# Vision tower with experts: runs of the second weights, idle products of TensorE, and the read-back of the choices

### What is the reference?

```python
h = einsum('bnf,df->bnd', patchify(x), W) + b + pos_emb            # 576 x 768 @ 768 x 192
# attention one: 3 heads of 64, scores times gamma**distance, softmax, group norm over each head
h = h + group_norm(softmax(q @ k.T / 8 * decay) @ v) @ Wo.T
# experts one: top 1 of 8, relu, 192 -> 768 -> 192
h = h + p * (relu(ln(h) @ wi[e]) @ wo[e])
# attention two: 12 heads of 16, a relative term q @ rel_emb[clip(i - j)]
h = h + softmax((q @ k.T + q_rel) * scale) @ v @ Wo + bo
# experts two: top 2 of 4 groups, top 2 of 8 experts in each: 4 choices of 32 a token, gelu
h = h + sum over choices of comb * (gelu(ln(h) @ W1[e] + b1[e]) @ W2[e] + b2[e])
```

### What was edited?

Four things change.

- The second weights of an expert, 768 rows of 192 numbers, are laid out in SBUF with row 384 b + 3 p + m on partition p, where it was 128 c + p. Three rows that follow each other in DRAM lie on one partition, so a run has 2,304 bytes and not 768. The transposes of the hidden rows take every third column to match.
- In attention two one idle product stands ahead of the turning of the exponentials, where there were two, and none ahead of the product with the values, where there was one.
- Nine idle products come ahead of the embedding. The zeros are written by VectorE first of all, and no longer by GpSimd ninth; the counts that others wait for go down by one.
- The rows of a choice lie at 5 p + t in DRAM for every p, where those of p of 64 and more lay at 320 + 4 (p - 64) + t. So each choice is read back by one transfer of 640 rows, where there were two of 320 and 256, and added by one instruction over 960 columns, where there were two of 768 and 192. Rows of the last tile's empty half are read and added too, and go nowhere.

```diff
-WARM_TURN, WARM_CONTEXT = 2, 1
+WARM_TURN, WARM_CONTEXT = 1, 0
+WARM_EMBED = 9
...
 def home(p):
-    return np.where(p < LAST, NT * p, NT * LAST + (NT - 1) * (p - LAST))
+    return NT * p
...
         def load_part(eng, l, k):
-            at = k * NP
-            eng.dma_start(parts[0:LAST, k], part_dram[l][at:at + NT * LAST].rearrange("(p t) n -> p t n", t=NT)).then_inc(s_parts[k], 16)
-            eng.dma_start(parts[LAST:, k, 0:NT - 1], part_dram[l][at + NT * LAST:at + TOK].rearrange("(p t) n -> p t n", t=NT - 1)).then_inc(s_parts[k], 16)
+            eng.dma_start(parts[:, k], part_dram[l][k * NP:(k + 1) * NP].rearrange("(p t) n -> p t n", t=NT)).then_inc(s_parts[k], 16)
...
             def own_w2(l):
                 for b in range(4):
-                    sp.dma_start(w2[:, b], W2d[l][LIST[b]].rearrange("(c p) m -> p c m", p=128)).then_inc(s_w2[l][b // 2], 16)
+                    sp.dma_start(w2[:, b].rearrange("p (b m) n -> p b (m n)", m=3), W2d[l][LIST[b]].rearrange("(b p m) n -> p b (m n)", p=128, m=3)).then_inc(s_w2[l][b // 2], 16)
...
                 def load_w2(q, s, e, cond):
-                    sp.dma_start(w2[:, q], W2d[l][bass.ds(e, 1)].rearrange("e (c p) m -> p (e c) m", p=128), cond=cond).then_inc(s_w2[l][s], 16)
+                    sp.dma_start(w2[:, q].rearrange("p (b m) n -> p b (m n)", m=3), W2d[l][bass.ds(e, 1)].rearrange("e (b p m) n -> p (e b) (m n)", p=128, m=3), cond=cond).then_inc(s_w2[l][s], 16)
...
-                    zero_bf[:],
...
+            dve.memset(zero_bf[:], 0.0).then_inc(s_blankbf, 1)
             dve.memset(ahead_of[:], 0.0)
...
-                whole = slice(0, NT - 1)
                 for k in range(CHOICES[l]):
-                    dve.wait_ge(s_parts[k], 64 if l and k == 0 else 32)
-                    dve.tensor_tensor(h[:, whole, :], parts[:, k, whole, :], h[:, whole, :], ALU.add)
-                    step(dve.tensor_tensor(h[0:LAST, NT - 1, :], parts[0:LAST, k, NT - 1, :], h[0:LAST, NT - 1, :], ALU.add))
+                    dve.wait_ge(s_parts[k], 32 if l and k == 0 else 16)
+                    step(dve.tensor_tensor(h[:], parts[:, k], h[:], ALU.add))
...
                 def turn_hidden(j):
-                            ins = pe.transpose(ps[:, 2 + b, 128 * m:128 * m + 128], act_rows[:, 384 * b + 128 * m:384 * b + 128 * m + 128], ident)
+                            ins = pe.transpose(ps[:, 2 + b, 128 * m:128 * m + 128], view(act_rows[:, 0:1], [[3, 128]], 384 * b + m), ident)
...
+            pe.wait_ge(s_blankbf, 1)
+            keep_warm(5, WARM_EMBED)
             pe.wait_ge(s_pad, 2)
             pe.wait_ge(s_step, 1)
             for k in range(KF):
```

More of the change, by code:

```diff
@@ L316, in vit_tower @@
         s_gp = sem("group_sums_in_psum")
+        s_blankbf = sem("zero_operand_written")
         s_gc = sem("centred")
@@ L515, in _ @@
             sp.dma_start(bo[:], A["L1_attn_bo"].partition_broadcast(128)).then_inc(s_attw[1], 16)
-            sp.wait_ge(s_pad, 11)
+            sp.wait_ge(s_pad, 10)
             for l in range(2):
@@ L569, in _ @@
                     pool.wait_ge(s_pad, n)
-                pool.memset(pad, NOWHERE if n == 10 else 0.0).then_inc(s_pad, 1)
-            pool.wait_ge(s_pad, 11)
+                pool.memset(pad, NOWHERE if n == 9 else 0.0).then_inc(s_pad, 1)
+            pool.wait_ge(s_pad, 10)
             pool.wait_ge(s_posld, 48)
@@ L648, in _ @@
             pool.memset(vblk[:], 0.0).then_inc(s_pad, 1)
-            pool.wait_ge(s_pad, 18)
+            pool.wait_ge(s_pad, 17)
             pool.tensor_copy(view(vblk[:, 0:1], [[VB, NI], [16, 4], [1, 3]], D),
@@ L765, in experts @@
                     act.activation(pick[1][:, 0:NT, :], gated[:, 0:NT, :], ACT.Exp).then_inc(s_re, 1)
-                    act.wait_ge(s_pad, 17)
+                    act.wait_ge(s_pad, 16)
                     store_tags()
@@ L1120, in experts @@
             def experts(l):
-                dve.wait_ge(s_pad, 17)
+                dve.wait_ge(s_pad, 16)
                 route(l)
@@ L1471, in experts @@
                 ne = E[l]
-                pe.wait_ge(s_pad, 17)
+                pe.wait_ge(s_pad, 16)
                 keep_warm(3, WARM_RANKS[l])
@@ L1618, in _ @@
             pe.wait_ge(s_gam, 32)
-            pe.wait_ge(s_pad, 9)
+            pe.wait_ge(s_pad, 8)
             norm(0)
```

### Where does the old version spend its time?

One profiled execution on the slowest core, in us unless ns is written; L12 is line 12 of the kernel. 1 busy time (PEld: TensorE's weight loads), 2 busy tenths in 40 slices (PEclk: granted clock), 3 DMA queues, 4 the chain that ended last, 5 costly groups with the idle time before them and its releaser, 6 DMA issues.

```text
span 403.3 us, 8976 instructions
## 1 busy us (share of the span) xinstructions
PE 365.3 (91%) x2890; PEld 237.9 (59%) x2890; DVE 189.0 (47%) x660; ACT 133.9 (33%) x301; POOL 95.5 (24%) x115
## 2 busy tenths in 40 slices
PE   4989799179999989999885899999999999999996
PEld 4866555025666756456643366666666666666664
DVE  5316475633334251777677543343334333433456
ACT  1045413003333324643422043343334334333420
POOL 5300300023233020700011142333233223323300
PEclk9999998559999999999986599999999999999999
DMA  8713996206449314894710055885796895996995
GB/s 260 203 53 76 255 263 230 88 21 159 132 101 241 110 39 132 229 225 126 175 45 18 27 152 147 231 240 160 199 234 197 223 251 162 246 269 172 249 271 139
DMA packets 64803, 68.04 MB, mean 169 GB/s; under 512 B 17997, under 2 KB 53423, under 8 KB 64652
## 3 DMA queue, kind: packets, MB, share of 16 engines
q1 hardware_dynamic: 59052, 58.22, 54.5%
q0 software_dynamic: 3312, 6.68, 5.9%
q10 hardware_dynamic: 2416, 2.85, 2.2%
HBM read 108.86 MB, written 10.33 MB: 296 GB/s over the span
## 4 chain that ended last, share of the span: by engine, by line
PE 72%; DVE 10%; DMA 9%; issue 2%; ACT 2%; POOL 1%; DVEq 1%; SPq 1%; ACTq 1%; POOLq 0%
PE ps L1265 61%; PE ps L1533 5%; DMA xg<-rows,idx 3%; PE ps L1513 3%; DMA w<-in_L_ffn_W 2%; DMA early<-parts 2%; DMA parts<-yw,into 2%; PE ps L1298 1%; PE ps L1383 1%; ACT xT L691 1%; PE ps L1422 1%; DVEq L367 1%; POOL rel L570 1%; ACTq L685 1%; DVE ctxr L954 1%
## 5 line engine op out<-in xcount | busy, mean ns | idle before, releaser
L1265 PE MATMUL ps<-kblk,xgT 96*64 96x384 f32 (+1 forms) x576 | 104.7, 506 | 1.3 <-issue 0.8
L1265 PE MATMUL ps<-w,hid 128*64 128x192 f32 x864 | 76.9, 326 | 1.2 <-ACT hid L790 0.9
L1265 PEld LDWEIGHTS ps<-w,hid 128*64 128x64 f32 x864 | 61.8, 137 | 21.0 <-issue 12.4
L1265 PEld LDWEIGHTS ps<-kblk,xgT 96*64 96x64 f32 (+1 forms) x576 | 39.4, 140 | 44.4 <-issue 42.3
L785 ACT ACTIVATE act_rows<-ps 128x384 f32<-128x384 f32 x72 | 35.4, 491 | 70.4 <-PE ps L1265 70.4
L621 POOL DMA_INDIRECT parts<-yw,into x31 | 31.6, 1019 | 110.1 <-DVE idx L1139 99.4
L1132 DVE TENSOR_TENSOR sel<-pos,table 128x320 bf16 x80 | 36.3, 494 | 39.9 <-issue 39.9
L614 POOL DMA_INDIRECT xg<-rows,idx x38 | 38.0, 1000 | 48.3 <-DVE idx L1139 38.4
L1265 PE MATMUL ps<-zero_bf 128*128 128x512 bf16 x159 | 45.0, 423 | 0.6 <-issue 0.6
L779 ACT ACTIVATE xgT<-ps 96x256 f32<-96x256 f32 x36 | 13.7, 380 | 83.8 <-PE ps L1513 83.8
L1180 DVE CAST into<-hold 128x1 uint32<-128x1 f32 x34 | 5.3, 155 | 67.3 <-PE ps L1265 67.3
(11 more groups left out here) (210 smaller groups left out, 404.7 us busy)
## 6 DMA issues: line engine op xcount, KB each, us to landing
w<-in_L_ffn_W SPq DMA_DIRECT2D x60, 576.0 KB
kblk<-in_L_ffn_W SPq DMA_DIRECT2D x60, 576.0 KB
kblk<-in_L_ffn_wi SPq DMA_DIRECT2D x20, 576.0 KB
w<-in_L_ffn_wo SPq DMA_DIRECT2D x20, 576.0 KB
reltab<-early ACTq DMA_DIRECT2D x5, 426.0 KB, 4.8
parts<-rel SPq DMA_DIRECT2D x2, 960.0 KB, 7.4
early<-in_patchesT SPq DMA_DIRECT2D x6, 288.0 KB, 3.8
early<-parts SPq DMA_DIRECT2D x5, 240.0 KB, 6.4
```

The costliest lines, as they stand in the source:

```text
L1265: return pe.matmul(o, a, b, start=start, stop=stop, skip_group_check=True)
```

### How long did it take before?

| | |
|---|---|
| median of three runs | 406.61 us |
| profiled execution | 405.09 us, span 403.3 us, mean granted clock 0.943 |
| TensorE (PE) busy | 365.3 us, 91% |
| VectorE (DVE) busy | 189.0 us, 47% |
| ScalarE (ACT) busy | 133.9 us, 33% |
| GpSimd (POOL) busy | 95.5 us, 24% |
| attention two | about 148 to 197 us |
| experts one, experts two | about 67 to 140 us, 200 to 401 us |
| idle products (L1265, zero_bf), 512 columns bf16 | 159, mean 423 ns of one, pipelined |
| transfers | 64,803 packets, 68.04 MB, mean 169 GB/s; 53,423 packets under 2 KB |

### Faster or slower?

Run time went down by 0.66%.

Medians of twenty executions each: 407.96 us before, 405.09 us after; the ratio is 0.9934 with a 95% interval of 0.9913 to 0.9956, so the kernel became 2.7 us faster (1.8 to 3.5). Forecast were 402.0 us and 4.6 us. All ratios here are taken over undisturbed executions, medians over all, so the two can differ a little.

A forecast was written before the change was run, and what follows sets the result against it. TensorE was taken to bound the places where a saving could count. From 406.6 us, 3.2 for attention two, 0.9 for the end and 0.5 for thinner transfers were subtracted, giving 402.0 us, range 399.5 to 405.0.

The forecast's parts named there:

- Warming brings nothing: Start: idle products ahead of the embedding gain 0 us, as it ran at clock 1.00 and what follows waits for positions.
- the strongest way to slower: Ranking before experts two: half clock 10 us longer, TensorE loses 5 us, kernel takes 407.0 us; chance of slower 0.05.
- Attention two: Attention two: dropping two of three idle products saves 3.6 us over eight units, less 0.4 us for VectorE: 3.2 us.
- The end: Kernel's end: half the issues and one addition per choice let the first banks' sums overtake TensorE's tail: 0.9 us.
- Second weights and strided transposes: Experts: longer runs thin transfers where TensorE waits for second weights and gathered rows, 0.5 us; strided transposes cost nothing.
- strided transposes cost nothing: Turning of hidden rows: no cost, since the b1 table's strided transposes took 273 ns as the others do.

### Why the prediction missed: the change's early idle products cost what was taken for nothing

Measured were 2.7 us faster (ratio 0.9934, 0.9913 to 0.9956), at 405.1 us; forecast were 4.6 us and 402.0 us, with 399.5 to 405.0 as the range. Of the 3.1 us between 402.0 and 405.1 us, 1.3 lie in the kernel before, which took 407.96 us over twenty executions where the forecast started from 406.6; the rest is gain that didn't come. The kernel did become faster, and by the traces in the two places that were named: attention two took 29.92 us for 31.97, and the stretch from the last turning of the hidden rows to the end 10.3 for 11.3. The main cause of the shortfall is the nine idle products ahead of the embedding: by themselves they made the old kernel 2.0 us slower. Next comes attention two, which gave 1.15 us less than expected.

- **"Warming brings nothing" was the step that failed.** This step put the nine products at nothing, because the embedding already ran at full clock and the norm behind it waits for the positions, which GpSimd has ready at about 16 us. The second half is right, and it is why the change loses here: the embedding got shorter, from 11.73 to 9.99 us, the norm could not start sooner, and TensorE stood idle for 1.36 us (0.84 in a second trace). Then the granted clock fell from 1.00, the level of 2.4 GHz, to 0.50, that of 1.2 GHz, at about 23 us, for 6.8 us (3.4 in the second trace). From the first projection of attention one to its first scores the kernel took 14.25 and 12.91 us instead of 11.35. With these products put into the old kernel alone, the kernel became 0.49% slower, 2.0 us (ratio 1.0049, 1.0010 to 1.0087). With them taken out of the changed kernel, it fell to 403.7 us, ratio 0.9883 (0.9832 to 0.9934, six executions), against 0.9926 (0.9893 to 0.9960) for the changed kernel on the same chip; the two intervals overlap, so this time agrees with the cause and doesn't prove it. With six more idle products in the norm, which close the gap and leave the nine in place, the clock stayed at 1.00 and the stretch took 11.34 us. That the idle time brings the fall is shown by this trace; its time, 404.7 us and ratio 0.9911 (0.9873 to 0.9948), is not clearly below that of the changed kernel. The clock had been named as the strongest way to slower, but for the ranking before experts two, and that stretch hardly changed (27.92 for 27.77 us).
- **The granted clock was misread at the start.** It reads 1.00 over the embedding before the change, from which full speed was taken. The count of matmuls says otherwise: in two windows of the kernel before, 4 and then 8 of the same matmuls started in a microsecond, at the same column of 1.00.

```profile
8.00:9.00 1.00, 1.00 (x4) 1.00 (x4) 0.00 (x0) 0.00 (x0) 0.00 (x0) 1.00 1.04 369
10.00:11.00 1.00, 1.00 (x8) 1.00 (x8) 0.00 (x0) 0.00 (x0) 0.00 (x0) 1.00 1.27 263
```

  In the changed kernel the idle products of 512 columns started 0.43 us apart at 2 to 4 us, and 0.23 us apart in the norm. The Trainium skill, "TensorE: Matmul & The Clock Gate", section "Wait — 56ns, not 53.3ns?", has 426.7 ns from start to start for 512 columns on a cold array; the trace agrees. The section "Seeing it yourself" of that page warns that the recorded clock events on trn2 have been seen to be unreliable; the 1.00 beside half the pace fits the warning, though it doesn't tell whether an event is wrong or missing there. The nine products did shorten the embedding; the loss came behind it.
- **Attention two: mechanism right, size off.** 3.2 us were expected, eight units at nearly 0.46 us, the price of two idle products. The stretch shrank by 2.05 us in the changed kernel and by 2.03 us with this part alone, which made the kernel 1.3 us faster (ratio 0.9967, 0.9933 to 1.0000). Only two of the seven gaps between exponentials gave nearly the full amount (0.44 and 0.43 us). In the first units the exponentials were hardly ahead of the idle products' end (ready at 172.91 us for a turning at 173.09), and between the last two VectorE, which also adds the finished output tiles, binds; that gap gave 0.03 us. One unit from the middle had been multiplied by eight.
- **The end: borne out by the traces.** 0.9 us were expected from reading each choice back with one transfer and adding it with one instruction; the stretch from the last turning to the end shrank by 1.0 us. It took 11.3 to 11.6 us in the three traces with two transfers a choice and 10.2 to 10.3 us in the five with one; no run timed this part by itself. The additions ended 2.13 us ahead of TensorE's last product instead of 0.13 behind it, and the last tile still follows TensorE.
- **Second weights and strided transposes: 0.5 us were expected, and no gain is seen.** The packets fell from 64,803 to 45,779, mainly by the longer runs of the second weights. The wait of 0.3 us for these weights was gone in four of the five traces with the longer runs, but the fifth waited 0.8 us for them in experts one. And turning every third column isn't free: the load of the stationary operand rose from 141 to 196 ns (141 again with neighbouring columns), a job from 5.80 to 5.83 us, 1.1 us over 36 jobs. That strided transposes cost nothing had been inferred from others with 32 columns, and from their matmul of 273 ns, not their load. The Trainium skill, "SBUF — State Buffer", section "Door 1: The DMA port swizzle", holds that up to four float32 a stride is free; here a step of three cost 55 ns a load, and the measurement decides.
- **What stays open.** By rows, -2.05 and -1.0 us, the embedding's net of about 2 us and the transposes' 1.1 us leave no gain, while the timing says 2.7 us. The intervals are wide enough for part of it (the change 1.8 to 3.5 us faster, the embedding part alone 0.4 to 3.5 us slower); what fewer packets saved in waits that the profiled execution before hardly had, or a different share of executions with a late clock in experts one, may be the rest. That late clock is large: the jobs of experts one took 45.9 to 46.5 us in five traces and 49.4 to 50.0 us in three, and the three include both traces in which the early fall had been removed, so a chance of it there can hide what the removal saves. Whether the one has to do with the other isn't shown. The runs don't tell these apart. The longer runs weren't timed with everything else of the change left as it was.

### What carries over to other kernels?

Idle products that make a stage faster pay only if what follows the stage waits for nothing else. When a stage ahead of a fixed arrival is made faster, the time saved becomes idle time of TensorE, and the clock can take back more than it was worth; stretch the filler up to the arrival in the same edit. Count the units that a saving reaches by their gaps over the whole stretch, and judge a strided operand by the length of its loads.

### What did the runs show of the hardware?

- An idle time of TensorE of 0.84 to 1.98 us ahead of the norm's transposes, at 19 to 21 us, was followed by the clock's fall to half at about 23 us, in all four traces that had it; in the four without it the clock stayed at 1.00 there.
- The column of the granted clock can read 1.00 while matmuls run at half their pace, at the start of the execution.
- The same kernel's clock rose from half at different times after the ranking: the jobs of experts one took 46.53 us in one trace and 50.02 in another, a difference larger than what any part of the change moved.
- TensorE's load of a stationary operand of 128 columns of float32 took 196 ns at a step of three and 141 ns at a step of one (medians of 216).
